# A two-layer GNN and MoE kernel: early token gathers, later row takes, and unread matrix products in the last layer and around the routers

**Profile.** The page is one execution under the profiler, slowest core; times in us unless marked ns, Lnnn a source line. Parts: engine busy times, 40 slices in busy tenths (PEclk is TensorE's granted clock), DMA queues, the critical chain, the costliest instruction groups (busy, mean ns, idle before and its releaser), DMA issues.

```text
span 1125.4 us, 29842 instructions
## 1 busy us (share of the span) xinstructions
PE 998.3 (89%) x11862; PEld 771.8 (69%) x11863; DVE 646.8 (57%) x1318; ACT 393.0 (35%) x649; POOL 108.5 (10%) x154
## 2 busy tenths in 40 slices
PE   5799887697989999998999999999999679945994
PEld 2244445677878998887998888899888534532441
DVE  6998677998895258488622222225812366664342
ACT  1343234576673146458411111114612512120111
POOL 2000000120000000000000000000000130101442
PEclk9899987799989999998999999999999779978998
DMA  4341153299986047378800000004342248155442
GB/s 137 132 158 38 38 209 112 73 369 357 326 323 234 19 168 279 131 270 324 292 19 9 19 19 19 9 19 168 120 188 85 56 128 267 48 197 118 124 131 66
DMA packets 62674, 163.00 MB, mean 145 GB/s; under 512 B 5793, under 2 KB 14433, under 8 KB 62561
## 3 DMA queue, kind: packets, MB, share of 16 engines
q1 hardware_dynamic: 52480, 133.45, 33.2%
q0 software_dynamic: 7280, 23.87, 6.8%
q10 hardware_dynamic: 2880, 5.24, 1.2%
HBM read 143.15 MB, written 20.71 MB: 146 GB/s over the span
## 4 chain that ended last, share of the span: by engine, by line
PE 59%; DVE 10%; issue 5%; ACT 4%; DMA 3%; ACTq 1%; DVEq 1%; POOL 0%; POOLq 0%; SPq 0%
PE PS L1413 46%; PE PS L1498 4%; DVE U L443 4%; PE PS L1602 3%; PE PS L1541 2%; ACT U L439 2%; PE PS L1623 2%; DMA R<-xn_tokens,U 1%; DMA base_rows<-U 1%; ACT R L1822 1%; PE PS L1406 1%; PE PS L1492 1%; DVE R L909 1%; ACT R L1750 1%; PE PS L1597 0%
## 5 line engine op out<-in xcount | busy, mean ns | idle before, releaser
L1413 PE MATMUL PS<-R,U 128*128 128x128 f16 x9600 | 554.0, 221 | 22.2 <-DVE R L880 18.6
L1413 PEld LDWEIGHTS PS<-R,U 128*128 128x128 f16 x9600 | 549.9, 99 | 28.4 <-DVE R L880 19.7
L443 DVE SCALAR_TENSOR_TENSOR U<-U 128x1024 f16<-128x1024 f32 x192 | 222.3, 1219 | 48.3 <-ACT U L439 46.7
L439 ACT ACTIVATE U<-U 128x1024 f16<-128x1024 f32 x192 | 186.5, 1049 | 76.0 <-issue 68.2
L1413 PE MATMUL PS<-U,R 128*128 128x512 f16 x480 | 107.0, 379 | 0.0
L880 DVE SCALAR_TENSOR_TENSOR R<-PS,R 128x512 f16<-128x512 f32 x20 | 13.8, 689 | 133.8 <-ACT R L1728 133.8
L1750 ACT ACTIVATE R<-PS,R 128x128 f32<-128x128 f32 x160 | 44.6, 370 | 131.2 <-PE PS L1413 131.2
L1321 PE MATMUL PS<-U,R 128*128 x312 | 76.5, 406 | 13.5 <-DVE U L840 12.2
L1413 PEld LDWEIGHTS PS<-U,R 128*128 128x128 f16 x480 | 46.1, 98 | 52.2 <-DVE R L901 0.5
L840 DVE TENSOR_SCALAR U<-R 128x1024 f16 x156 | 74.3, 476 | 0.2
L1321 PEld LDWEIGHTS PS<-U,R 128*128 x312 | 32.1, 103 | 57.6 <-issue 27.7
(11 more groups left out here) (323 smaller groups left out, 789.5 us busy)
## 6 DMA issues: line engine op xcount, KB each, us to landing
U<-in_L_ffn_wv_dram SPq DMA_DIRECT2D x32, 1024.0 KB, 7.5
U<-in_L_ffn_w_dram SPq DMA_DIRECT2D x30, 1024.0 KB, 5.4
U<-in_L_ffn_wg_dram SPq DMA_DIRECT2D x28, 1024.0 KB, 6.9
U<-in_L_ffn_W_dram SPq DMA_DIRECT2D x24, 512.0 KB, 9.3
slots_y<-R ACTq DMA_DIRECT2D x20, 256.0 KB, 2.6
edge_counts<-R SPq DMA_DIRECT2D x16, 256.0 KB, 2.0
U<-in_L_ffn_wg_dram SPq DMA_DIRECT2D x2, 2048.0 KB, 15.3
U<-edge_counts SPq DMA_DIRECT2D x1, 4096.0 KB, 14.0
```

The costliest lines, as they stand in the source:

```text
L439: nc.scalar.activation(half(block, 0, range(PIECE)), piece, ACT.Copy, scale=W_UP).then_inc(hi_done, 1)
L443: nc.vector.scalar_tensor_tensor(half(block, 1, range(PIECE)), piece, W_UP, half(block, 0, range(PIECE)), ALU.mult, ALU.subtract).then_inc ...
L1413: last = nc.tensor.matmul(out, left(a), right(b), start=(start and n == 0 and a + b == 0), stop=(stop and n == len(pairs) - 1 and a == 1))
```

**Starting point.**

| | before |
|---|---|
| median of 3 runs | 1124.27 us (1123.99 to 1124.55) |
| profiled execution, time | 1127.19 us |
| profiled execution, span | 1125.4 us |
| TensorE busy | 998.3 us (89%) |
| VectorE busy | 646.8 us (57%) |
| ScalarE busy | 393.0 us (35%) |
| GpSimd busy | 108.5 us (10%) |
| mean granted TensorE clock | 0.942 |

**Computes.**

```python
x = x + gnn0(_layernorm(x))      # normalised adjacency @ (x W.T + b)
x = x + ffn0(_layernorm(x))      # 8 experts, top 2: silu(h wg + bg) * (h wv + bv) @ w2, h = x w1 + b1
x = x + gnn1(_layernorm(x))      # x wc + mean over neighbours of (x wn) + bias
x = x + ffn1(_layernorm(x))      # last layer, below

# last layer: router, top 2, then one expert for each token (the larger index of its kept two)
logits = x_flat @ Wr + br
vals, idx = jax.lax.top_k(logits, 2)
scores = softmax(vals)
for i in range(8):
    yi = gelu(x @ W2[i] * (x @ W1[i])) @ W3[i]
    y = where(i_max == i, yi, y)
out = sum over the two choices of where(token_mask, y, x) * score
```

**Patch.** It has three parts. The first three slots' tokens of the last layer are gathered one behind the other, slots 0 and 1 into buffers of their own, and the base-row stores wait for the gather of slot 2. A slot's base rows are taken by ScalarE behind the next slot's Gelu, and GpSimd issues the next rows ahead of the sums. TensorE makes `[128 x 128] x [128 x 512]` bf16 products that nobody reads at fourteen places, and the transposes of the expert biases move from the third to the sixth tile.

```diff
@@ buffers
+        x1_first = region(10400, 2, D, of=TAIL)
@@ sync
-                sp.wait_ge(x1tr_ps, 1)
+                sp.wait_ge(x1_in, 16)
                 for i in range(NT):
                     sp.wait_ge(base_ready, i + 1)
                     sp.dma_start(base_d[i * P:(i + 1) * P, :], BASE[:, i, :]).then_inc(base_out, 16)
@@ gpsimd
                 def next_rows1(j):
-                    pool.wait_ge(base_taken, j + 2)
+                    pool.wait_ge(base_taken, j + 1)
...
-                tokens1(slot1_tok[:, 0:1])
-                for j in (1, 2):
-                    pool.wait_ge(x1tr_ps, j)
-                    tokens1(slot1_tok[:, j:j + 1])
+                tokens1(slot1_tok[:, 0:1], x1_first[:, 0, :], x1_in0)
+                tokens1(slot1_tok[:, 1:2], x1_first[:, 1, :], x1_in1)
+                tokens1(slot1_tok[:, 2:3])
                 pool.wait_ge(base_out, 16 * NT)
                 rows1(slot1_tok[:, 0:1])
-                pool.wait_ge(base_taken, 1)
-                rows1(slot1_tok[:, 1:2])
...
                     tokens1(x_idx)
+                    next_rows1(j)
                     sums1(j)
-                    next_rows1(j)
+                next_rows1(known)
                 sums1(known)
-                next_rows1(known)
+                next_rows1(rest1)
                 sums1(rest1)
@@ tensor
+                def stay_busy(bank, n):
+                    for _ in range(n):
+                        nc.tensor.matmul(PS[:, bank, :], ones_b[:, :], ones_b[:, 0:1].broadcast_to([P, HALF]), start=True, stop=True)
@@ tensor, first GNN step and router 0
-                    if i == 2:
+                    if i == 5:
                         pe.wait_ge(cb_made, NT)
                         pe.wait_ge(bias_in, 48)
...
                 logits(NT - 3)
+                stay_busy(5, 4)
                 token_transposes(NT - 1)
...
                 logits(NT - 1).then_inc(r0.logits_ps, 1)
+                stay_busy(3, 17)
                 positions(pe, r0)
+                stay_busy(3, 6)
                 pe.wait_ge(first_hots, 1)
...
                 last.then_inc(first_ps, 1)
+                stay_busy(3, 18)
...
                 x_transposes()
+                stay_busy(3, 4)
                 hidden(0)
+                stay_busy(3, 12)
                 pe.wait_ge(list_hots, 1)
...
                 pe.wait_ge(r0.dest_ready, 1)
+                stay_busy(6, 8)
@@ tensor, second GNN step
+                stay_busy(4, 28)
                 pe.wait_ge(cb_seen, 1)
...
                 pe.wait_ge(lo_done, split_before + 2 * DK)
+                stay_busy(4, 14)
...
                     if i == 0:
+                        stay_busy(4, 4)
                         features(0)
@@ tensor, router 1 and last layer
                 last.then_inc(r1.pairs_ps, 1)
+                stay_busy(3, 4)
                 positions(pe, r1)
+                stay_busy(3, 20)
...
-                        pe.wait_ge(x1_in, s * 16 + 48)
+                        pe.wait_ge(x1_in, s * 16 + 16)
...
-                pe.wait_ge(x1_in, 16)
-                x1_transposes()
+                stay_busy(3, 20)
+                pe.wait_ge(x1_in0, 16)
+                x1_transposes(x1_first[:, 0, :])
+                stay_busy(3, 3)
...
-                pe.wait_ge(x1_in, 32)
-                x1_transposes()
+                pe.wait_ge(x1_in1, 16)
+                x1_transposes(x1_first[:, 1, :])
@@ scalar
-                    if i == 3:
+                    if i == 6:
                         act.wait_ge(bias_ps, 1)
...
-                act.wait_ge(base_in, 16)
-                take_rows().then_inc(base_taken, 1)
...
                     nc.scalar.activation(act_out, act_in, ACT.Gelu).then_inc(gelu_done, 1)
-                    act.wait_ge(base_in, s * 16 + 32)
-                    act.wait_ge(y1_sb, s + 2)
+                    act.wait_ge(base_in, s * 16 + 16)
+                    act.wait_ge(y1_sb, s + 1)
                     take_rows()
-                    nc.scalar.activation(row_idx, slot1_tok[:, ds(s + 2, 1)], ACT.Copy).then_inc(base_taken, 1)
+                    nc.scalar.activation(row_idx, slot1_tok[:, ds(s + 1, 1)], ACT.Copy).then_inc(base_taken, 1)
+                act.wait_ge(base_in, more * 16 + 16)
+                act.wait_ge(y1_sb, more + 1)
+                take_rows().then_inc(base_taken, 1)
```

More of the change, by code:

```diff
@@ L491, in gnn_moe_two_layer_kernel @@
         picked_in = [sem(f"picked_in{i}") for i in range(PICKS)]
-        (ab_ps, x1tr_ps, x1T_ready, left_ready, prod_ready, gelu_done, atr_ps, aT_ready, y1_ps, y1_sb, x1_in, x_here,
+        (ab_ps, x1tr_ps, x1T_ready, left_ready, prod_ready, gelu_done, atr_ps, aT_ready, y1_ps, y1_sb, x1_in, x_here, x1_in0, x1_in1,
          base_taken, base_ready, base_out, base_in, out_stored) = (
-            sem(n) for n in "ab_ps x1tr_ps x1T_ready left_ready prod_ready gelu_done atr_ps aT_ready y1_ps y1_sb x1_in x_here "
+            sem(n) for n in "ab_ps x1tr_ps x1T_ready left_ready prod_ready gelu_done atr_ps aT_ready y1_ps y1_sb x1_in x_here x1_in0 x1_in1 "
                             "base_taken base_ready base_out base_in out_stored".split())
@@ L736, in _, with tokens1 @@
                 pool.wait_ge(xn_out, 32 * NT)
-                def tokens1(idx):
-                    nc.gpsimd.indirect_dma_start(x1_slot, None, xn_d, bass.IndirectOffsetOnAxis(idx, 0)).then_inc(x1_in, 16)
+                def tokens1(idx, to=x1_slot, done=x1_in):
+                    nc.gpsimd.indirect_dma_start(to, None, xn_d, bass.IndirectOffsetOnAxis(idx, 0)).then_inc(done, 16)
                 def rows1(idx):
@@ L1593, in _, with x1_transposes @@
                 last.then_inc(list_ps, 1)
-                def x1_transposes():
+                def x1_transposes(rows=x1_slot):
                     for k in range(DK):
-                        last = nc.tensor.transpose(PS[:, 7, k * P:(k + 1) * P], x1_slot[:, k * P:(k + 1) * P], ident[:, :])
+                        last = nc.tensor.transpose(PS[:, 7, k * P:(k + 1) * P], rows[:, k * P:(k + 1) * P], ident[:, :])
                     last.then_inc(x1tr_ps, 1)
```

**Predicted.** The prediction took TensorE to bound most of the kernel, but to idle at a lowered clock where the change acts. Gains of 4.5 + 3.2 + 2.5 = 10.2 us gave 1114 us, range 1108 to 1120.

**After the run.** Run time went down by 0.74%.

| | before | after |
|---|---|---|
| median | 1124.13 us (1122.16 to 1124.55, 4 runs) | 1115.43 us (1111.36 to 1116.52, 4 runs) |
| ratio | | 0.9926 (95% interval 0.9908 to 0.9943) |
| profiled execution, time | 1127.19 us | 1111.36 us |
| profiled execution, span | 1125.4 us | 1109.6 us |
| TensorE busy | 998.3 us | 1024.7 us |

The ratio is a gain of 8.3 us (6.4 to 10.3). The spans of the two profiled executions differ by 15.8 us, because the one of before lay 3 us above its kernel's median and the one of after was the fastest of its four (the others took 1115.03, 1115.84 and 1116.52 us).

What follows compares the result with a forecast made beforehand.

Steps and rivals of the forecast that it cites:

- The bias wait: First GNN step: TensorE's 3.30 us stand for the last bias load goes, with about 1.2 us of slowed matmuls: 4.5 us.
- The start of the last layer: Last layer's first slots: slot 3's token gather issued 3.5 us earlier, plus 1 us for base-row stores sharing no late gathers.
- the slots: Last layer's steady slots: expected to stay as they are, TensorE-bound.
- The end: Last slot of the last layer: its rows are asked for one slot later, and their landing adds about 1.3 us.
- The unread products: Around router 0, second GNN step's first tiles and first slots: 2.5 us net gain, at about 0.22 us cost each at full clock.
- Around router 1: Clock is 0.50 there, but VectorE's chain of small operations sets the pace, so a faster TensorE shortens little.
- The way to a slower kernel: Ahead of both routers' products and first transposes: products at 0.44 us each overrun some 12 us, 1126 us; slower chance 0.05.

**Why the prediction came out right.**

The prediction was 1114 us, in a range of 1108 to 1120; measured were 1115.43 us, 8.3 us (6.4 to 10.3) faster than before. The main cause is two waits that are gone: TensorE's for the last bias load in the first GNN step, and GpSimd's for slot 0's base rows ahead of the fourth token gather of the last layer. With the unread products taken out of the changed kernel it was still 6.5 us faster than before (ratio 0.9942). Alone, the moved bias transposes brought 3.8 us (ratio 0.9966) and the new order of the last layer 2.8 us (0.9975); together 6.6 us, so they add up within their intervals. Early gathers and later row takes were not timed apart, so their shares below are read from stages.

**The bias wait, sized 4.5 us: 3.8 us (2.4 to 5.3).** The prediction added the 3.30 us of idle TensorE and 1.2 us for the slowed matmuls behind. By the profiles router 0 was reached 48.0 and 46.0 us after the start of the first tile with the transposes in the old place, and 41.8, 41.8 and 41.9 us after it in the new place, all without unread products ahead of it. Of the 48.0 us, which are those of the execution that the prediction was read from, 1.5 us have nothing to do with the wait: the last sixteen logits products took 3.42 us there at a clock of 0.68, and 1.97 us in the execution with 46.0 us. It reaches the end whole: with the move alone the lead was 4.2 us at router 0 and 4.2 us after the last expert slot, although the DMA engines are about fully busy in the first expert slots (0.90 to 0.98 between 225 and 325 us of the execution before). How long TensorE stood depends on how early it came: 3.30 us in one execution, 1.85 us in another where the first tiles ran longer at the half clock. What stays nearly fixed is the landing of the load, which released TensorE 15.5 and 14.9 us after the start of the first tile, so the measure is when TensorE gets past it and not how long it stood. The matmuls behind the wait lost more than the 1.2 us of the prediction: the fourth tile's sixteen products took 5.30 and 5.05 us against 3.61.

**The start of the last layer, sized 3.5 us for the earlier gather and 1 us for the stores: 3.6 and about 1.4 us.** From the first row gather to the last `up` it was 72.6 to 73.1 us in three kernels with the old order and 68.9 to 69.8 us in five with the new (means 72.9 and 69.3; counted to the start of its last product). The prediction's 3.5 us was the wait for slot 0's rows; the gather of slot 3 moved by 4.7 us (7.60 us behind the first row gather, then 2.93), as GpSimd also issues it ahead of the row gather of slot 1, which cost 0.95 us. Only 3.6 us of it reached the last `up`: from the gather of slot 3 to there it took 65.0 to 65.5 us in the old order and 66.0 to 66.9 in the new, so the slots took back 1.1 us, which the prediction had as unchanged. That its 3.5 us came out so well is partly luck. The stores began 1.2 to 1.5 us later against the token lists (5.9 and 6.2 us before, 7.4 us in the new order) and were done earlier on the mean: from the lists to the first row gather 22.4 and 20.1 us in the old order, 18.8, 20.3 and 20.5 in the new, all without products. The scatter (2.3 and 1.7 us) is larger than the gain, so the 1.4 us is a mean and no more. The two late token gathers no longer run among the stores. The Trainium skill, "DMA: Bandwidth & Descriptors", section "Issuing engines are not separate DMA queues", says that transfers started by different engines share the same DMA engines and interleave; by that rule stores that run without the two gathers could be expected to take less time, and the traces agree in direction, though no more clearly than that scatter allows: 13.9 and 16.5 us from first store to first row gather in the old order, 11.4, 12.9 and 13.2 us in the new.

**The end, sized 1.3 us: 2.4 us. Of the terms that could be measured this one was most off.** The prediction saw that the last rows would be asked for one slot later, but took too little for their way. From the last `up` to the last sum it was 6.0 us in all three kernels with the old order and 8.4 to 8.7 us in five kernels with the new. The request leaves after the Gelu of the last slot (1092.08 us), takes 4.1 us to land and 0.63 us to be copied, while the last product ended at 1094.85. So the new order wins 3.57 + 1.39 - 2.44 = 2.5 us by the stages, and 2.8 us (1.5 to 4.0) timed alone; the prediction had 3.2.

**The unread products, sized 2.5 us net: not settled.** The full change is 1.8 us faster than the same kernel without them, and an interval of about 2.6 us to either side holds zero as well as the 2.5 us. What they do is clear only by stage. They took 2.8 us from the second GNN step, where the first tile's twelve products ran 2.76 us in place of 5.20. From the third GNN tile to router 0 they took 0.4 us (29.3 us in two profiles, 29.4 to 29.8 in three without them): the last sixteen logits products ran 1.97 us behind them, against 2.09 to 2.48 without. In the first expert slot there is a gain too, but it is lost again. The hidden products ran at full clock (96 in 5.5 us in place of 8.0 us). The gate products behind them started no sooner, 11.5 us from the start of the hidden ones in both executions, since VectorE's operands came no sooner; but 288 of them ran in 16.25 us in place of 17.88. So the second slot was reached 2.0 us sooner behind router 0 (41.9 to 42.0 us, against 43.8 to 44.1 in five profiles without). There TensorE waited 2.75 us for the next operands from VectorE, in place of 1.13 to 1.27, the 96 products behind the longer wait took 7.16 us against 5.53, and at the fourth slot nothing was left (119.7 to 119.8 us against 119.2 to 119.9). Around router 1 the clock bought nothing, as the prediction had it: from the router's first operation to the token lists it took 14.1 to 14.2 us with the products and 14.1 without.

**The way to a slower kernel, all products at half clock, some 12 us of overrun: it did not come.** The twenty products ahead of the token lists took 6.03 us, 0.30 each: the clock was 0.51 over the first of them and 1.00 from 996 us on. They ended at 998.8, just as the operands of the next product were ready. Those around router 0 did not hold up its products either (5.0 to 5.1 us behind its first operation with and without them). Of the others, those of the second GNN step outlasted its idle time: from VectorE's signal behind the last expert slot (`cb_seen`) to the step's first products it went 7.2 to 8.0 us in the three kernels that had them and 6.4 us without, a loss that is already within the 2.8 us. The twenty ahead of the last layer's first transposes delayed these by 3.9 us (8.7 us after the token lists in place of 4.8), and in the new order this cost nothing that can be seen. Put into the kernel before, where these transposes release the base-row stores, the same 162 products moved the start of the stores back by 3.1 to 3.4 us and on the mean of twelve runs brought nothing (ratio 0.9996). But nine of these runs averaged 1120.6 us, 2.4 us faster than before, and three took 1126.3 to 1128.5 us at the lowest mean clocks of the twelve. No profile was taken of the three, so what they lost, and whether the later stores have a part in it, is open.

The Trainium skill, "TensorE: Matmul & The Clock Gate", section "Part 1: The HAM clock gate", says that the throttled clock is the default state and that activity releases it. The traces agree: 0.51 in the window in which the twenty products began, 1.00 in the next.

**What to carry to other kernels.**

Look for waits of an in-order engine on something that is needed much later: moving one operation three tiles later, and issuing a gather without first waiting for another one's rows to be taken, won 3.8 and 2.8 us, with no work saved. When a prefetch is moved behind other work to free the start, price its last instance too, since nothing hides it there: here 2.4 us of 5.0 were given back at the end. Matmuls in idle time to hold the clock can shorten only a stage in which TensorE's own work comes next on the path: 2.8 us in the second GNN step, nothing around router 1. A lead can be lost again at the next wait, as the 2.0 us of the first expert slot were. Ahead of an operation that releases a DMA such matmuls delay that DMA, here by 3.1 to 3.4 us.

**What the runs showed of the hardware.**

The spread of one program was larger than the parts under study: the kernel before took 1120.85 to 1125.91 us over 23 runs on one chip, and identical code up to router 0 took 48.0 and 46.0 us in two profiled executions. Of these 2.0 us, 0.5 is the landing of the last bias load (TensorE was released 15.5 and 14.9 us after the start of the first tile) and 1.5 the clock over the last sixteen logits products: 0.68 in the window from 184 to 188 us in the one, 0.92 in the other. TensorE had stood 1.06 us ahead of the transposes just before these products in both. How early the clock rose in the first tiles made no such difference: it was 0.94 from 144 to 148 us in the execution with 48.0 us and 0.70 in the other, but the one that came early stood longer for the load, 3.30 us against 1.85. The clock was then 0.76 from 156 to 160 us behind the longer wait and 0.58 behind the shorter.
